# Filter layer: end strips of both halves joined, down-sampling as two accumulating matmuls

### What does this kernel compute?

```python
# UP = DOWN = 2, 12 taps each, SLOPE = 0.2, GAIN = sqrt(2)
y = conv1d(conv1d(x, up_f, axis=2), up_f, axis=3)      # zeros between samples: 64x64 -> 138x138
y = leaky_relu(y + bias, SLOPE) * GAIN
out = conv1d(conv1d(y, dn_f, axis=2), dn_f, axis=3)    # stride 2: 138x138 -> 64x64
```

### What does the change do?

The up-sampling matrix gets ten further columns, a copy of columns 64 to 73, so that t1, `z` and `zr` are 148 wide, and columns 128 to 147 are the ends of half 1 and of half 0, side by side. `down_rows` loads them as one strip of 20 per plane, whose results go to one place (in the first half's part of G, partition groups 2 and 3). `down_columns` has a matrix of 128x64 for each t; both products go to the same 64 partitions, the second added to the first.

```diff
@@ -56,7 +56,9 @@
 MAIN, REST = 128, 32
 TAIL = (UPLEN - MAIN) // 2
 HALF = W + TAPS - 2
-STRIPS = [slice(0, 32), slice(32, 64), slice(64, HALF)]
+STRIPS = [slice(0, 32), slice(32, 64)]
+ENDS = HALF - W
+WIDE = UPLEN + ENDS
 SLOPE = 0.2
 GAIN = 2.0 ** 0.5
 
@@ -836,9 +838,9 @@
 TURNS = [(range(8, 12), 7, 1), (range(0, 4), 6, 2), (range(4, 8), 0, 2), (range(12, 14), 1, 3), (range(14, 16), 2, 3)]
 
 
-def group_of(t, k, own):
-
-    return 2 * t + k if k < 2 else 2 * (1 - t) + own // KINDS
+def ends_group(own):
+
+    return 2 + own // KINDS
 
 
 def conv_layer(nc, d, keep, mem, block, banks):
@@ -1076,9 +1078,9 @@
     ones, diagonal, scales = mem.sb("ones2", [C, W]), mem.sb("diagonal2", [C, 2, C]), mem.sb("scales2", [P, 2, NSTEP, KINDS])
     ot = mem.sb("ot2", [W, RQ, NQ, C])
     ut, dh, dm, dr, bias = (keep[n] for n in ("ut", "dh", "dm", "dr", "bias2"))
-    t1 = [mem.sb(f"t1s{u}", [KINDS * H, PAIRS, UPLEN]) for u in range(2)]
-    z = [[mem.sb(f"z{u}{k}", [MAIN, PAIRS, UPLEN]) for k in range(KINDS)] for u in range(2)]
-    zr = [mem.sb(f"zr{u}", [P, UPLEN]) for u in range(2)]
+    t1 = [mem.sb(f"t1s{u}", [KINDS * H, PAIRS, WIDE]) for u in range(2)]
+    z = [[mem.sb(f"z{u}{k}", [MAIN, PAIRS, WIDE]) for k in range(KINDS)] for u in range(2)]
+    zr = [mem.sb(f"zr{u}", [P, WIDE]) for u in range(2)]
     g = [mem.sb(f"g{u}", [P, 2, PLANES, H]) for u in range(2)]
     T1, Y, G, O = keep["bank_pairs"]
     NORM, SCALES = 3, 3
@@ -1135,7 +1137,7 @@
         def copy_t1(c):
             dve.wait_ge(s["t1_done"], c + 1)
             after(dve, s["y_done"], (KINDS + 1) * (c - 1))
-            nc.vector.tensor_copy(t1[c % 2][:, :, :], t1_bank(c)[:, :, 0:UPLEN]).then_inc(s["t1_copied"], 1)
+            nc.vector.tensor_copy(t1[c % 2][:, :, :], t1_bank(c)[:, :, 0:WIDE]).then_inc(s["t1_copied"], 1)
 
         def copy_g(c):
             dve.wait_ge(s["g_done"], c + 1)
@@ -1186,9 +1188,9 @@
             for k in range(KINDS):
                 act.wait_ge(s["y_done"], (KINDS + 1) * c + k + 1)
                 for a in range(PAIRS):
-                    evacuate(z[c % 2][k][:, a, :], Y[:, k, UPLEN * a:UPLEN * (a + 1)], bias[:, plane(c, a, k):plane(c, a, k) + 1])
+                    evacuate(z[c % 2][k][:, a, :], Y[:, k, WIDE * a:WIDE * (a + 1)], bias[:, plane(c, a, k):plane(c, a, k) + 1])
             act.wait_ge(s["y_done"], (KINDS + 1) * (c + 1))
-            evacuate(zr[c % 2][W:, :], O[W:, c % 2, 0:UPLEN], bias[W:, C + c:C + c + 1])
+            evacuate(zr[c % 2][W:, :], O[W:, c % 2, 0:WIDE], bias[W:, C + c:C + c + 1])
 
     @block.tensor
     def _(pe):
@@ -1216,8 +1218,8 @@
             after(pe, s["t1_copied"], c if c > 1 else 0)
             pe.wait_ge(s["xt_ready"], KINDS * (c + 1))
             for a in range(PAIRS):
-                last = nc.tensor.matmul(t1_bank(c)[:, a, 0:UPLEN], xt[W * a:W * (a + 1), c, :, :].rearrange("w k h -> w (k h)"),
-                                        ut[W * a:W * (a + 1), 0:UPLEN], start=True, stop=True)
+                last = nc.tensor.matmul(t1_bank(c)[:, a, 0:WIDE], xt[W * a:W * (a + 1), c, :, :].rearrange("w k h -> w (k h)"),
+                                        ut[W * a:W * (a + 1), 0:WIDE], start=True, stop=True)
             last.then_inc(s["t1_done"], 1)
 
         def up_rows(c):
@@ -1225,7 +1227,7 @@
             for k in range(KINDS):
                 part = slice(H * k, H * (k + 1))
                 after(pe, s["z_ready"], EVACUATED * (c - 1) + PAIRS * (k + 1) if c else 0)
-                nc.tensor.matmul(Y[:, k, 0:PAIRS * UPLEN], ut[part, 0:MAIN], t1[c % 2][part, :, :].rearrange("p a i -> p (a i)"),
+                nc.tensor.matmul(Y[:, k, 0:PAIRS * WIDE], ut[part, 0:MAIN], t1[c % 2][part, :, :].rearrange("p a i -> p (a i)"),
                                  start=True, stop=True).then_inc(s["y_done"], 1)
 
         def rest_rows(c):
@@ -1234,7 +1236,7 @@
             if c == 0:
                 pe.wait_ge(s["t1_copied"], 2)
             for a in range(PAIRS):
-                last = nc.tensor.matmul(O[W + REST * a:W + REST * (a + 1), c % 2, 0:UPLEN], ut[:, UPLEN:UPLEN + REST], t1[c % 2][:, a, :],
+                last = nc.tensor.matmul(O[W + REST * a:W + REST * (a + 1), c % 2, 0:WIDE], ut[:, WIDE:WIDE + REST], t1[c % 2][:, a, :],
                                         start=True, stop=True)
             last.then_inc(s["y_done"], 1)
 
@@ -1245,41 +1247,44 @@
             after(pe, s["g_copied"], c - 1)
             def strip(t, k, own, start):
 
-                at, width = 32 * group_of(t, k, own), STRIPS[k].stop - STRIPS[k].start
-                first = W * t + STRIPS[k].start
-                nc.tensor.matmul(G[at:at + width, c % 2, H * (PLANES * t + own):H * (PLANES * t + own + 1)],
-                                 z[c % 2][own % KINDS][:, own // KINDS, first:first + width], dm[:, :], start=start, stop=False)
-
-            def rest(t, k, owns):
-
-                at, width = 32 * group_of(t, k, owns.start), STRIPS[k].stop - STRIPS[k].start
-                first = W * t + STRIPS[k].start
+                at, first = 32 * (2 * t + k), W * t + STRIPS[k].start
+                nc.tensor.matmul(G[at:at + 32, c % 2, H * (PLANES * t + own):H * (PLANES * t + own + 1)],
+                                 z[c % 2][own % KINDS][:, own // KINDS, first:first + 32], dm[:, :], start=start, stop=False)
+
+            def strip_ends(own):
+
+                at = 32 * ends_group(own)
+                nc.tensor.matmul(G[at:at + 2 * ENDS, c % 2, H * own:H * (own + 1)],
+                                 z[c % 2][own % KINDS][:, own // KINDS, 2 * W:], dm[:, :], start=False, stop=False)
+
+            def rest(at, width, t, columns, owns, stop):
+
                 sums = G[at:at + width, c % 2, PLANES * H * t:PLANES * H * (t + 1)].rearrange("p (n w) -> p n w", n=PLANES)
-                return nc.tensor.matmul(sums[:, owns.start:owns.stop, H - TAIL:H], zr[c % 2][:, first:first + width],
-                                        dr[:, TAIL * owns.start:TAIL * owns.stop].rearrange("p (n w) -> p n w", w=TAIL), start=False, stop=k == 2)
+                return nc.tensor.matmul(sums[:, owns.start:owns.stop, H - TAIL:H], columns,
+                                        dr[:, TAIL * owns.start:TAIL * owns.stop].rearrange("p (n w) -> p n w", w=TAIL), start=False, stop=stop)
 
             for own in range(PLANES):
                 for t in range(2):
                     for k in range(2):
                         strip(t, k, own, own == 0)
             for k in range(KINDS):
-                for t in range(2):
-                    for a in range(PAIRS):
-                        strip(t, 2, KINDS * a + k, False)
+                for a in range(PAIRS):
+                    strip_ends(KINDS * a + k)
             for t in range(2):
                 for k in range(2):
-                    rest(t, k, range(PLANES))
-            for t in range(2):
-                for a in range(PAIRS):
-                    last = rest(t, 2, range(KINDS * a, KINDS * (a + 1)))
+                    first = W * t + STRIPS[k].start
+                    rest(32 * (2 * t + k), 32, t, zr[c % 2][:, first:first + 32], range(PLANES), t == 0)
+            for a in range(PAIRS):
+                owns = range(KINDS * a, KINDS * (a + 1))
+                last = rest(32 * ends_group(owns.start), 2 * ENDS, 0, zr[c % 2][:, 2 * W:], owns, True)
             last.then_inc(s["g_done"], 1)
 
         def down_columns(c):
             pe.wait_ge(s["g_copied"], c + 1)
             after(pe, s["o_copied"], PAIRS * (c - 1))
+            planes = g[c % 2][:, :, :, :].rearrange("p t n w -> p t (n w)")
             for t in range(2):
-                last = nc.tensor.matmul(O[W // 2 * t:W // 2 * (t + 1), c % 2, 0:PLANES * H], dh[:, t, :],
-                                        g[c % 2][:, t, :, :].rearrange("p n w -> p (n w)"), start=True, stop=True)
+                last = nc.tensor.matmul(O[0:W, c % 2, 0:PLANES * H], dh[:, t, :], planes[:, t, :], start=t == 0, stop=t == 1)
             last.then_inc(s["o_done"], 1)
 
         up_columns(0)
@@ -1744,8 +1749,8 @@
             "stats": [mem.sb(f"stats{i}", [P, k, 6]) for i, k in enumerate(NSTATS)],
             "placed": [mem.sb(f"placed{i}", [P, NQ, 6 * k]) for i, k in enumerate(NSTATS)],
             "vecs": mem.sb("vecs", [P, 10]),
-            "ut0": mem.sb("ut0", [P, UPLEN + REST]), "ut": mem.sb("ut", [P, UPLEN + REST]),
-            "dh0": mem.sb("dh0", [P, 2, W // 2]), "dh": mem.sb("dh", [P, 2, W // 2]),
+            "ut0": mem.sb("ut0", [P, WIDE + REST]), "ut": mem.sb("ut", [P, WIDE + REST]),
+            "dh0": mem.sb("dh0", [P, 2, W]), "dh": mem.sb("dh", [P, 2, W]),
             "dm": mem.sb("dm", [MAIN, H]), "dr": mem.sb("dr", [P, P // REST * TAIL]),
             "bias2": mem.sb("bias2", [P, C + C // (P // REST)]),
             "fold": mem.sb("fold", [P, C]),
@@ -1844,13 +1849,14 @@
     rest = np.zeros((2, H, 2, REST // 2), f)
     for k in range(2):
```

(15 more changed lines are left out.)

### What does the profiler show before the change?

One profiled execution on the slowest core, in us unless ns is written; L12 is line 12 of the kernel. 1 busy time (PEld: TensorE's weight loads), 2 busy tenths in 40 slices (PEclk: granted clock), 3 DMA queues, 4 the chain that ended last, 5 costly groups with the idle time before them and its releaser, 6 DMA issues.

```text
span 137.8 us, 6149 instructions; the slowest of 8 cores (136.0 to 137.8 us)
## 1 busy us (share of the span) xinstructions
PE 123.1 (89%) x2733; PEld 84.8 (62%) x2733; DVE 97.0 (70%) x229; ACT 73.4 (53%) x160; POOL 40.6 (29%) x52
## 2 busy tenths in 40 slices
PE   5788999899889997999999998988999999999910
PEld 5774668667667945533578565666687677676300
DVE  7477999989537795796696656855776682747862
ACT  4067888977947465622461475557006604498130
POOL 7547898766454000590000000000000000652000
PEclk9999999999999999999999999999999999999995
DMA  3899700000000000000000000000000210505002
GB/s 123 187 275 199 240 4 5 0 5 10 5 5 5 0 0 5 5 0 0 5 0 0 0 5 5 7 5 5 5 0 0 54 32 5 38 8 43 2 0 76
DMA packets 3786, 4.70 MB, mean 34 GB/s; under 512 B 1520, under 2 KB 2736, under 8 KB 3760
## 3 DMA queue, kind: packets, MB, share of 16 engines
q1 hardware_dynamic: 3760, 4.31, 14.2%
HBM read 3.52 MB, written 0.26 MB: 27 GB/s over the span
## 4 chain that ended last, share of the span: by engine, by line
PE 70%; DVE 12%; ACT 8%; issue 4%; DMA 3%; DVEq 0%; SPq 0%; ACTq 0%
PE pair L1613 14%; PE pair L1021 10%; PE pair L711 5%; PE pair L180 5%; PE pair L701 5%; PE pair L1250 4%; PE pair L1228 4%; DMA xw<-in_xw 3%; PE pair L730 3%; PE pair L1219 2%; ACT X L597 2%; PE pair L669 2%; PE pair L1629 2%; PE pair L1281 2%; PE pair L1056 2%
## 5 line engine op out<-in xcount | busy, mean ns | idle before, releaser
L1386 POOL TENSOR_TENSOR straight<-column,part_cols 128x512 f32<-128x512 f32 x2 | 2.6, 1288 | 57.3 <-DVE column L1448 55.9
L423 POOL TENSOR_TENSOR X<-X,mx 128x1024 f32<-128x1024 f32 (+1 forms) x10 | 15.7, 1577 | 5.3 <-DVE mx L500 5.3
L1021 PE MATMUL pair<-xs,w1s 96*32 96x256 f32 (+1 forms) x216 | 15.9, 451 | 0.4 <-ACT xs L982 0.4
L1182 ACT ACTIVATE z<-pair,bias 128x138 f32<-128x138 f32 x32 | 9.4, 377 | 7.0 <-PE pair L1228 7.0
L180 PE MATMUL pair<-ident 128*128 128x128 f32 x98 | 12.7, 281 | 0.2 <-DVE x L516 0.2
L1021 PEld LDWEIGHTS pair<-xs,w1s 96*32 96x32 f32 x216 | 6.8, 110 | 9.5 <-issue 5.4
L180 PEld LDWEIGHTS pair<-ident 128*128 128x128 f32 x98 | 11.5, 192 | 1.2 <-issue 0.8
L1613 PE MATMUL pair<-held_yd,w 32*32 32x512 f32 x128 | 11.6, 601 | 0.0
L496 DVE TENSOR_TENSOR X<-pair,table 128x1024 f32<-128x1024 f32 (+1 forms) x10 | 10.0, 1005 | 1.2 <-PE pair L701 1.1
L1613 PE MATMUL pair<-held_xyd,w 32*32 32x512 f32 x160 | 10.6, 602 | 0.0
L620 ACT ACTIVATE PT<-pair 128x512 f32<-128x512 f32 x16 | 8.8, 595 | 3.3 <-PE pair L711 3.2
(11 more groups left out here) (195 smaller groups left out, 287.3 us busy)
## 6 DMA issues: line engine op xcount, KB each, us to landing
w3p<-in_w3p SPq DMA_DIRECT2D x1, 544.0 KB, 6.1
w3m<-in_w3m SPq DMA_DIRECT2D x1, 544.0 KB, 6.5
xw<-in_xw SPq DMA_DIRECT2D x2, 256.0 KB, 3.9
x<-in_x SPq DMA_DIRECT2D x1, 512.0 KB, 6.3
masks<-in_masks SPq DMA_DIRECT2D x1, 384.0 KB, 5.1
own<-x SPq DMA_DIRECT2D x8, 32.0 KB, 2.1
own_mask<-head_sig SPq DMA_DIRECT2D x8, 32.0 KB, 3.2
out<-y SPq DMA_DIRECT2D x2, 128.0 KB, 2.1
```

What stands on the lines that cost most here:

```text
L423: nc.gpsimd.tensor_tensor(groups(X[j % DEEP], w), groups(X[j % DEEP], w), spread_out(mx[j % DEEP], w), ALU.subtract)\
L1021: last = nc.tensor.matmul(acc[half][g][C * b:C * b + C, columns], wts[:, 3 * g + row, :], xs[:, b, rows.start + row:rows.stop + row, :].re ...
L1182: nc.scalar.activation(dst, src, ACT.Prelu, bias=bias, alpha=SLOPE).then_inc(s["z_ready"], 1)
```

### What were the times without the change?

| | us |
|---|---|
| median of 3 runs | 140.45 |
| lowest to highest | 139.28 to 141.88 |
| the profiled execution | 139.5 |
| its span, slowest core | 137.8 |
| PE busy | 123.1 (89%) |
| DVE busy | 97.0 (70%) |
| ACT busy | 73.4 (53%) |

### What happened to the run time?

The kernel now needs 3.7% more time.

The changed kernel takes 145.3 us (median; 144.21 to 145.88) against 140.26 us before: a ratio of 1.037, 95% interval 1.028 to 1.047. It is slower, by about 5.0 us. The profiled execution took 145.5 us, with a span of 143.7 us on its slowest core and a granted clock of 0.985 there; before it was 139.5, 137.8 and 0.987, so the clock plays no part.

A forecast was written before the change was run, and what follows sets the result against it. The prediction took TensorE's matmuls to bound the filter layer: 0.3 + 0.06 - 0.08 = 0.28 us a step, times eight 2.2 us, on 140.26 us before. It forecast 142.6 us, range 140.0 to 144.8, most likely within 2%.

The forecast's parts named there:

- What sets the pace: Filter layer: TensorE sets the pace through its matmuls, only two issue gaps between them in repeating steps; no other engine gains.
- What the joined strips bring: Strips and rests: fewer passes save at most 0.135 us a step, put at 0.08; up-sampling 7% wider costs 0.06 us.
- The doubled work in one place: down_columns: four passes must follow each other, 0.4 us more a step, part hidden by an early start, 0.3 us net.
- the sum: Net cost of one filter layer step: 0.3 + 0.06 - 0.08 = 0.28 us.
- The eight steps: Filter layer: 0.28 us a step times eight steps gives 2.2 us, nearly all on the path.
- way to the other side: Step bound by issuing load-matmul pairs: 0.135 us gained, accumulation hidden, 0.46 us issue gap gone; about 139.5 us; no chance given.

### Why was the prediction wrong?

The main cause of the measured outcome: the two products of down_columns, the down-sampling of a step of the layer, became matmuls 64 output partitions wide that accumulate in one place. This costs a step in two ways of similar size. The doubled work of the partition groups costs 0.43 us, and the 64-wide shape, which does not run beside the 32-wide matmuls around it, 0.57 us. The rest of the change gives back 0.02 us. Together they made a step 3.23 us long where it was 2.25 us, and the kernel 145.3 us where it was 140.3 us. The kernel before with the wide down_columns alone took 145.25 us; the changed kernel with the down_columns of before (the ends of half 1 left out) took 139.81 us, and its step 2.23 us.

- **What sets the pace.** Said: TensorE, through its matmuls. Right: all of the longer step is found in TensorE's timeline, and no other engine became the limit.
- **What the joined strips bring.** Said: at most 0.135 us a step and probably 0.08 us, and 0.06 us lost again to the 7% of width, a net of -0.02 us. Right in size: in the changed kernel with the down_columns of before, 0.80 us from strips to down_columns became 0.72 us, the two up-sampling stretches grew by 0.02 and 0.04 us, and a step went from 2.25 to 2.23 us. The reason given, that the ends remain two rounds deep in two groups, was not tested by itself. 0.02 us a step is too little to be seen in the kernel's time (ratio 0.998, 0.994 to 1.002).
- **The doubled work in one place.** Said: four passes of 0.21 us in place of two, 0.4 us more, part of it hidden because down_columns can start early in groups free of end strips, 0.3 us net. Right in mechanism, too small by 0.13 us: with the same work in 32-wide matmuls a step took 2.66 us, 0.43 us more than the 2.23 us with two passes, two passes of 0.215 us. None of it hides. down_columns does start early, 0.72 us behind the strips, but it does so with two passes as with four: this early start is the 0.08 us of the joined strips, and the sum counted it twice. The kernel with four 32-wide matmuls took 142.12 us, near the 142.6 us that was forecast for the whole change; that is in part luck, since the eight times of its step cost do not carry through either (last point).
- **The step that failed.** The sum let down_columns keep, without a word on it, what it had beside it: it counted on starting early while the last strip work is still under way, and left rest_rows (the up-sampling's last ten rows), in the two other groups, at no cost. With a 64-wide down_columns both need matmuls of different shape to run side by side, and the runs showed that they do not. In the wide form down_columns started 0.90 us behind the strips, where 32-wide matmuls with the same work started 0.72 us behind them, and rest_rows, which before the change had started 0.01 us behind its first pass, started 1.00 us behind it and put its 0.38 us on the path. With a single wide matmul a step, half of the work, down_columns again started 0.90 us behind the strips and rest_rows again behind its end. That is 0.57 us a step that the sum did not have, twice the whole forecast of 0.28 us; with the 0.13 us that did not hide, 0.28 + 0.57 + 0.13 is the 0.98 us that a step lost. "TensorEngine Tiling (Array Packing)" of the Trainium skill, Key Properties, has the rule: changing the tiling mode, not merely the tile, drains TensorE, while different tiles work in parallel. The trace agrees: 0.01 us between the starts in one mode, 1.00 us across two. That 32-wide matmuls of the two stages overlap could be read in the trace before the change (down_columns at 87.88 us, rest_rows at 87.89 us); the repeating steps before the change have no 64-wide matmul from which the other half could have been read.
- **The eight steps.** Said: the cost per step, times eight. That does not carry through: 8 x 0.98 is 7.8 us, and 5.0 us were measured. From its first up_columns to the transposes of its output the layer took 23.57 us on the profiled core before and 28.43 us after, 4.9 us more. One core of the kernel before had no irregular step; it took 21.97 us for the same stretch, and against it the change costs 6.46 us (after the change all cores took 28.42 or 28.43 us): five repeating steps make 4.9 us of that, the start 0.14 us, and all behind the last up_rows 1.37 us, where three more down_columns lie. Those three cost less than three times 0.98 us. Two of them have no rest_rows beside them to lose and went from about 0.55 to 1.01 us each, and behind the other the last strips had waited for ScalarE's evacuation before (1.18 and 0.38 us in the chain below), so that the longer down_columns falls in part into that wait. The rest of the difference is in the steps before the change: six of the eight cores had gaps of "issue" in TensorE's work, time in which it waited for nothing that the profile shows. On the profiled core they are 0.56 and 0.46 us, and the two steps that hold them took 3.10 and 3.00 us, 1.60 us more than two of 2.25 us. After the change no core has such a gap, and 6.46 - 1.60 is the 4.86 us of the profiled core. The forecast named such a gap only in its way to the other side, for a faster step; here they went with a slower one. Why they went was not tried.

The end of the layer in the chain before the change (start us, us, what), where the last strips (96.13) start only when ScalarE is through:

```profile
93.75 0.72 PE pair L1228 x4
94.46 0.04 issue
94.50 1.18 ACT z L1182 x4
95.68 0.03 issue
95.71 0.38 ACT zr L1182
96.09 0.04 issue
96.13 0.88 PE pair L1250 x48
```

And the same place after it, where the chain goes on through the down-sampling and no row of ScalarE is left in the chain:

```profile
98.57 0.70 PE pair L1230 x4
99.27 1.01 PE pair L1287 x4
```

### What carries over to other kernels?

Before merging or widening a matmul in a stretch of tiled ones, look in the timeline at what starts within some 0.01 us of it. In this kernel that work rode free only beside matmuls of its own tile width, and the change of width cost more (0.57 us a step) than doubling the passes (0.43 us). If two products must be summed, splitting them into matmuls of the old width, with twice the instructions, can be the cheaper form: 142.12 us against 145.3 us here. Whether rest_rows as a 64-wide matmul would have run beside the wide down_columns was not tried. And removing small loads brought little here: 12 of 64 strip and rest passes a step were worth 0.08 us.

### What did the runs show of the hardware?

- Starts don't keep the order of the program across tiles. Before the change rest_rows, the later one in the program, started at 87.89 us and the second batch of down_columns passes at 88.10 us. In the changed kernel with down_columns split into four 32-wide matmuls, rest_rows comes after down_columns in the program too, and started at 88.80 us, before the second batch of down_columns passes at 88.94 us. "TensorE: Matmul & The Clock Gate" of the Trainium skill, under The mechanism in its part on packing small matmuls, has matmuls start and end strictly in program order; the starts here differ from that.
- Accumulating a second product onto the same partitions cost nothing beyond its passes: two more accumulating passes of 256 columns added 0.43 us to a step, 0.215 us each, 32 wide (2.23 to 2.66 us) as well as 64 wide (2.80 to 3.23 us). Two passes that follow each other in one place without accumulation started 0.22 us apart (87.88 and 88.10 us before the change).
- The gaps of "issue" in TensorE's work don't go with the length of a step alone. With the joined strips no core had one at steps of 3.23 and 2.80 us, one core had 0.18 us at 2.66 us, and five of eight had 0.45 to 0.72 us, near the layer's end, at 2.23 us. With the unjoined strips of before and the wide down_columns, seven of eight cores had 0.26 to 0.56 us even at a step of 3.17 us. In the kernel before all of them lie in the same two stages, in the strips of the second step and in the rests of the fifth. Their cause wasn't tested.
